# Layer 0's attention: weighing between the next batch's raw scores, and batch 0's inputs in transfers of their own

**Profile.** How to read it: one execution, slowest core, us unless ns; L and a number is a source line. 1 busy time by engine, 2 the same in 40 slices (tenths; PEclk the granted TensorE clock), 3 DMA queues, 4 the chain that set the end, 5 groups by cost and what they waited for, 6 DMA issues and landing times.

```text
span 516.2 us, 7733 instructions
## 1 busy us (share of the span) xinstructions
PE 384.6 (75%) x2678; PEld 301.5 (58%) x2679; DVE 370.4 (72%) x1494; ACT 170.2 (33%) x332; POOL 46.5 (9%) x70
## 2 busy tenths in 40 slices
PE   2663879879788634566645639999999998459997
PEld 2541646546457523334532237989889897458886
DVE  2689672887713449999967975738889779988961
ACT  2242335163251251222317024453555352011141
POOL 2029000000000000000000001520010000101110
PEclk9956857759559775555667678999999999859999
DMA  5151000000008223000021000000000000000001
GB/s 138 31 181 42 1 1 0 2 1 1 1 0 258 71 108 86 1 1 1 16 56 14 5 0 2 2 0 1 1 1 2 1 1 1 0 2 0 1 11 30
DMA packets 14806, 13.85 MB, mean 27 GB/s; under 512 B 2666, under 2 KB 11440, under 8 KB 14768
## 3 DMA queue, kind: packets, MB, share of 16 engines
q1 hardware_dynamic: 13928, 12.83, 8.4%
q10 hardware_dynamic: 840, 0.53, 0.6%
HBM read 10.07 MB, written 2.16 MB: 24 GB/s over the span
## 4 chain that ended last, share of the span: by engine, by line
PE 49%; DVE 38%; ACT 4%; issue 4%; DMA 3%; ACTq 1%; POOL 0%; SPq 0%; DVEq 0%
PE PS L841 11%; PE PS L829 11%; DVE Z L1507 5%; DVE Z L1349 4%; DVE Z L1501 4%; DVE Z L1499 3%; ACT big L1105 3%; PE PS L568 3%; PE PS L895 2%; PE PS L634 2%; DVE y L1298 2%; PE PS L946 2%; DVE weff L1453 1%; DVE junk L1591 1%; DVE qk L1418 1%
## 5 line engine op out<-in xcount | busy, mean ns | idle before, releaser
L1237 ACT ACTIVATE Z<-PS,b1c 128x256 f32<-128x256 f32 x128 | 53.7, 471 | 49.5 <-PE PS L829 48.8
L841 PE MATMUL PS<-big,Z 128*128 128x128 f32 x512 | 62.7, 276 | 0.0
L829 PE MATMUL PS<-yT,big 128*128 128x256 f32 x256 | 61.0, 381 | 1.9 <-ACT yT L1037 1.9
L841 PEld LDWEIGHTS PS<-big,Z 128*128 128x128 f32 x512 | 61.1, 192 | 1.7
L829 PEld LDWEIGHTS PS<-yT,big 128*128 128x128 f32 x256 | 46.2, 190 | 7.9 <-ACT yT L1037 2.8
L1304 DVE SCALAR_TENSOR_TENSOR x<-PS,gate,x 128x256 f32<-128x256 f32 x24 | 11.6, 482 | 44.2 <-PE PS L600 25.1
L1037 ACT ACTIVATE Z<-PS 128x512 fp32r<-128x512 f32 (+3 forms) x36 | 18.5, 526 | 74.3 <-PE PS L541 40.2
L1349 DVE TENSOR_REDUCE Z<-PS 128x4 f32<-128x1024 f32 x32 | 37.9, 1217 | 5.6 <-PE PS L534 5.4
L444 POOL TENSOR_TENSOR rstd<-veps,halfc 128x2 f32<-128x2 f32 x16 | 11.1, 695 | 301.2 <-DVE veps L1290 301.2
L1507 DVE TENSOR_TENSOR_SCAN Z<-Z,Dw 128x17 f32<-128x17 f32 x158 | 30.6, 194 | 6.4 <-DMA Dw<-dD 6.4
L1298 DVE TENSOR_SCALAR y<-x,mv,rstd 128x128 f32<-128x128 f32 x64 | 24.4, 492 | 10.7 <-POOL rstd L444 9.7
(11 more groups left out here) (307 smaller groups left out, 802.4 us busy)
## 6 DMA issues: line engine op xcount, KB each, us to landing
big<-in_L_ffn_W SPq DMA_DIRECT2D x1, 2048.0 KB
dD<-Dun SPq DMA_DIRECT2D x1, 816.0 KB, 3.8
Dw<-dD SPq DMA_DIRECT2D x1, 663.0 KB
x<-in_x SPq DMA_DIRECT2D x1, 512.0 KB, 4.2
cx<-in_ctx SPq DMA_DIRECT2D x1, 512.0 KB, 5.5
ads<-in_L_ffn_W SPq DMA_DIRECT2D x8, 64.0 KB
We<-in_L_ffn_We SPq DMA_DIRECT2D x1, 512.0 KB
f<-in_L_ffn_w SPq DMA_DIRECT2D x2, 256.0 KB
```

Of the source, the lines that this page charges most:

```text
L829: mm = pe.matmul(PS[:, 2 + 2 * (n % 2) + c // 2, (c % 2) * S:(c % 2 + 1) * S], w1[:, e, c * P:(c + 1) * P], yT[:, b, :], start=True, stop= ...
L841: mm = pe.matmul(PS[:, 6 + n % 2, t * D:(t + 1) * D], hT[:, CH * (n % 2) + c, t * P:(t + 1) * P], w2[:, e, c, :], start=(c == 0), stop=(c ...
L1237: last = act.activation(hT[:, CH * (n % 2) + c, :], PS[:, 2 + 2 * (n % 2) + c // 2, (c % 2) * S:(c % 2 + 1) * S], ACT.Relu, bias=b1c[:, e ...
```

**Timings so far.**

| what | value |
|---|---|
| time, median of 3 | 517.77 us (517.16 to 521.16) |
| profiled execution, time | 518.05 us |
| its span | 516.2 us |
| granted clock of PE, mean | 0.792 |
| PE busy | 384.6 us (75%) |
| DVE busy | 370.4 us (72%) |
| ACT busy | 170.2 us (33%) |
| POOL busy | 46.5 us (9%) |

**Task.**

```python
x = x + tanh(g_xattn[0]) * attention16heads(ln(x), ctx, W_q, W_k, W_v, W_o, b_o)      # layer 0
x = x + tanh(g_ffn[0]) * adapter(ln(x), sum_k weights[k] * W[ids[k]], b)
x = x + tanh(g_xattn[1]) * dtw_align(ctx, ln(x))                                      # layer 1
... # mixture of 8 experts; layers 2 and 3
```

**Modification.** Five things are changed. (1) x and the context come as batch 0 and the rest; W_q and W_k come over ACT's own queue; the adapter's ids come early. The context of batches 1 to 3 is transposed between batch 0's raw scores. (2) `weigh` is cut in halves: the first stays in its place, the other three go between the next batch's raw scores, and `back`, `turn` and `finish` move to later steps. (3) The next batch's projections are ordered head group by head group, with the adapter behind the first; layer norm 2 comes one batch later. (4) POOL fills its tables while DVE splits batch 0's q and k, and no longer splits the context: ACT and PE do that in layer 1, by copies to bf16 and products with minus the identity. (5) DVE's squares of the context move from ahead of the first projection to batch 0's end, and its constants from there to layer 1, ahead of the scan; PE turns the adapter's sum (`weff`) in batch 1.

```diff
 @@ loads (SP, ACT)
-            sp.dma_start(x[:], xin).then_inc(s["ld_x"], 16)
-            sp.dma_start(cx[:], cin).then_inc(s["ld_cx"], 16)
+            sp.dma_start(x[:, 0:T], xin[:, 0:T]).then_inc(s["ld_x"], 16)
+            sp.dma_start(cx[:, 0:T], cin[:, 0:T]).then_inc(s["ld_c0"], 16)
+            sp.dma_start(spl[:], a["t_split"]).then_inc(s["ld_q0"], 16)
...
+            sp.dma_start(cx[:, T:], cin[:, T:]).then_inc(s["ld_cx"], 16)
...
+            sp.dma_start(x[:, T:], xin[:, T:]).then_inc(s["ld_x1"], 16)
...
+            act.dma_start(wq[:], a["L0_xattn_W_q"]).then_inc(s["ld_q0"], 16)
+            act.dma_start(wk[:], a["L0_xattn_W_k"]).then_inc(s["ld_q0"], 16)
 @@ POOL
-            rstds(0)
-
-            pool.memset(yzd[:], 0.0).then_inc(s["padded"], 1)
+            inv_std(0, 0)
+            pool.wait_ge(s["ln_y"], 1)
+            pool.wait_ge(s["cst_v"], 1)
             pool.memset(Dun[:, 0:LAGMAX, :], BIG).then_inc(s["padded"], 1)
             pool.memset(Dun[:, LAGMAX + H:ROWS, :], 0.0).then_inc(s["padded"], 1)
+            pool.memset(sc[:], 0.0).then_inc(s["padded"], 1)
...
+            pool.memset(yzd[:], 0.0).then_inc(s["padded"], 1)
+            for b in range(1, B):
+                inv_std(0, b)
...
-            for k in range(T):
-                own(pool.tensor_copy(c3[:, 0, k], halves[k]))
...
-            pool.tensor_copy(c3[:, 2], crem).then_inc(s["c3_s"], 1)
 @@ PE
-            def weigh(b, jp):
-
-                for jj in range(2):
+            def weigh(b, jp, *halves_):
+
+                for jj in halves_:
...
             for b in range(B):
-                pe.wait_ge(s["q0_s"], NJ * (b + 1))
                 for n in range(8):
+                    if b == 0 and 2 <= n < 5:
+                        if n == 2:
+                            pe.wait_ge(s["ld_cx"], 32)
+                            turn_context(0)
+                        turn_context(n - 1)
+                    if b == 1 and n == 1:
+                        norms()
+                        pe.wait_ge(s["weff_s"], 1)
+                        pe.transpose(PS[:, 6, S:S + P], weff[:], ident[:]).then_inc(s["weffT_p"], 1)
+                    if b and n == 1:
+                        weigh(b - 1, 0, 1)
                     if b and n == 2:
+                        if b >= 3:
+                            pe.wait_ge(s["ln_yT"], nth_T(2, b - 3))
+                        pe.wait_ge(s["st_e"], 4 * b)
+                        weigh(b - 1, 1, 0)
+                    if b and n == 3:
+                        weigh(b - 1, 1, 1)
+                    if b and n == 5:
                         back(b - 1)
...
-                weigh(b, 0)
-                if b:
-                    adapt(b - 1)
...
+                if b >= 2:
+                    ln_T(2, b - 2)
+                weigh(b, 0, 0)
                 pe.wait_ge(s["st_e"], 4 * b + 4)
                 if b + 1 < B:
-                    project(b + 1)
-                weigh(b, 1)
-                if b:
-                    pe.wait_ge(s["x1"], b)
-                    ln_T(2, b - 1)
+                    project(b + 1, 0)
+                    if b:
+                        adapt(b - 1)
+                    for j in range(1, NJ):
+                        project(b + 1, j)
+                    values(b + 1)
 @@ DVE
-            norm(0, 0)
-            v.wait_ge(s["cxT_s"], 3)
-            own(v.tensor_tensor(sqc[:, 0], cxT[:, :, 0:H], cxT[:, :, 0:H], ALU.mult))
-            v.tensor_tensor(sqc[:, 1], cxrT[:], cxrT[:], ALU.mult).then_inc(s["sqc_s"], 1)
-            v.wait_ge(s["ld_w0"], 112)
+            v.wait_ge(s["ld_q0"], 48)
...
+                    if b >= 2 and j == 0:
+                        adapted(b - 2)
...
-                    adapted(b - 1)
+                    else:
+                        normalised(b - 2)
```

More of the change, by code:

```diff
@@ L78 @@
 POS = {b: n for n, b in enumerate(LAST)}
-GROUPS = ([[(0, b)] for b in range(B)] + [[(L, b)] for b in range(B) for L in (1, 2)] + [[(3, b)] for b in range(B)]
+FIRST = [(0, b) for b in range(B)] + [(1, 0), (1, 1), (2, 0), (1, 2), (2, 1), (2, 2), (1, 3), (2, 3)]
+GROUPS = ([[g] for g in FIRST] + [[(3, b)] for b in range(B)]
           + [[(4, 0)], [(4, 1)], [(5, 0)], [(4, 2)], [(5, 1)], [(4, 3)], [(5, 2)], [(5, 3)], [(6, 0)], [(6, 1)],
              [(6, 2)], [(7, 0)], [(6, 3)], [(7, 1)], [(7, 2)], [(7, 3)]])
-ORDER = ([(0, b) for b in range(B)] + [(L, b) for b in range(B) for L in (1, 2)] + [(3, b) for b in range(B)]
+ORDER = (FIRST + [(3, b) for b in range(B)]
          + [(4, 0), (4, 1), (5, 0), (4, 2), (5, 1), (4, 3), (5, 2), (5, 3), (6, 0), (6, 1), (6, 2), (7, 0),
             (6, 3), (7, 1), (7, 2), (7, 3)])
-ORDER_T = ([(0, 0)] + [o for b in range(B + 1) for o in ((0, b + 1), (1, b - 1), (2, b - 1)) if 0 <= o[1] < B]
+ORDER_T = ([(0, 0), (0, 1), (0, 2), (1, 0), (0, 3), (1, 1), (2, 0), (1, 2), (2, 1), (2, 2), (1, 3), (2, 3)]
            + [(3, 0), (3, 1), (3, 2), (5, 0), (3, 3), (5, 1), (5, 2), (5, 3), (6, 0), (6, 1), (6, 2), (7, 0),
@@ L155, in build @@
         identb = sb("identb", [P, P], BF16); twob = sb("twob", [P, P], BF16)
-        minus = sb("minus", [P, P])
+        minus = sb("minus", [P, P]); minusb = sb("minusb", [P, P], BF16)
         ones = sb("ones", [P, P])
@@ L214, in build @@
         sqc = Y[:, 0:ND * B * H].rearrange("p (k b s) -> p k b s", k=ND, b=B)
-        crem = Y[:, B * S:2 * B * S].rearrange("p (k b d) -> p k b d", k=T, b=B)
         dsum = Y[:].rearrange("p (c s) -> p c s", c=W)
@@ L277, in build @@
         dD = nc.dram_tensor("dD", (P, ROWS * W1C), F32, kind="Internal").ap()
-        names = """ln_mv ln_rstd ln_y ln_T ln_yT ld_x ld_cx ld_w0 ld_gate ld_ids ld_ads ld_mix ld_moe ld_l2 ld_l3 ld_tab cst cst_v ld_lane
+        names = """ln_mv ln_rstd ln_y ln_T ln_yT ld_x ld_x1 ld_c0 ld_cx ld_q0 ld_w0 ld_gate ld_ids ld_ads ld_mix ld_moe ld_l2 ld_l3 ld_tab cst cst_v sel_s ld_lane
             own_dve own_dp own_pool lg_s gates padded
@@ L284, in build @@
             bb_s sqc_s aa_p aa_s dist_p bbk_s dsq d_s d_w d_w2 d_pad d_r0 d_r1 d_r2 df_p rl_s sg_s cd_p codes codes_e cl_r clT_p ct_s cs_r
-            last_s last_r mv_s xn_p V_s dV_p g_s g_r e_s e_p vr_s vr_p hl_s lo_s p_s ex_p x2 c3_s
+            last_s last_r mv_s xn_p V_s dV_p g_s g_r e_s e_p vr_s vr_p hl_s lo_s p_s ex_p x2 c3_p c3_s
             b1_s wt_s wtT_p wtT_s b2_p b2_s mm1_p mm1_s mm2_p mm2_s x3
@@ L304, in lnbank @@
             if L < 4:
-                return {0: 7, 1: 6, 2: 6, 3: 0}[L]
+                return {0: 7, 1: 6, 2: 5 if b < 2 else 6, 3: 0}[L]
             return {5: 1 if b < 2 else 0, 6: bank6(b), 7: banks7(b)[0]}[L]
@@ L325, in span @@
             return slice(min(b for _, b in g) * T, (max(b for _, b in g) + 1) * T)
+        halves = (cx[:].rearrange("p (b t) d -> p b t d", t=T)[:, :, 0, :], cxr[:])
         @block.sync
@@ L331, in _ @@
             cin = a["ctx_1024"].rearrange("b (t p) d -> p (b t) d", p=P)
-            sp.dma_start(x[:], xin).then_inc(s["ld_x"], 16)
-            sp.dma_start(cx[:], cin).then_inc(s["ld_cx"], 16)
+            sp.dma_start(x[:, 0:T], xin[:, 0:T]).then_inc(s["ld_x"], 16)
+            sp.dma_start(cx[:, 0:T], cin[:, 0:T]).then_inc(s["ld_c0"], 16)
+            sp.dma_start(spl[:], a["t_split"]).then_inc(s["ld_q0"], 16)
+            sp.dma_start(wv[:], a["L0_xattn_W_v"]).then_inc(s["ld_w0"], 16)
+            sp.dma_start(idsb[:], a["L0_ffn_ids"][None, :]).then_inc(s["ld_ids"], 16)
+            sp.dma_start(cx[:, T:], cin[:, T:]).then_inc(s["ld_cx"], 16)
             sp.dma_start(cxr[:], a["ctx_back"].rearrange("b p d -> p b d")).then_inc(s["ld_cx"], 16)
-            for dst, nm in ((wq, "W_q"), (wk, "W_k"), (wv, "W_v"), (wo, "W_o")):
-                sp.dma_start(dst[:], a["L0_xattn_" + nm]).then_inc(s["ld_w0"], 16)
-            sp.dma_start(spl[:], a["t_split"]).then_inc(s["ld_w0"], 16)
             sp.dma_start(selc[:], a["t_sel"]).then_inc(s["ld_w0"], 16)
[L339 to L345, removed]
+            sp.dma_start(wo[:], a["L0_xattn_W_o"]).then_inc(s["ld_w0"], 16)
             sp.dma_start(rows[0:1, 0, :], a["L0_xattn_b_o"][None, :]).then_inc(s["ld_w0"], 16)
[L347 to L350, removed]
+            sp.dma_start(x[:, T:], xin[:, T:]).then_inc(s["ld_x1"], 16)
             sp.dma_start(wB[:], a["L0_ffn_weights"][None, :].partition_broadcast(P)).then_inc(s["ld_mix"], 16)
@@ L359, in _ @@
                 sp.dma_start(adb[k:k + 1, :], a["L0_ffn_b"][bass.ds(i, 1), :]).then_inc(s["ld_ads"], 16)
+            for n, nm in enumerate(("g_xattn", "g_ffn")):
+                sp.dma_start(gate[:, 4 * n:4 * n + 4],
+                             a[nm][None, :].partition_broadcast(P)).then_inc(s["ld_gate"], 16)
+            sp.dma_start(onesz[:], a["t_onesz"]).then_inc(s["ld_lane"], 16)
+            sp.dma_start(lane0[:], a["t_lane0"]).then_inc(s["ld_lane"], 16)
+            sp.dma_start(lastsel[:], a["t_lastsel"]).then_inc(s["ld_lane"], 16)
+            sp.dma_start(prob[:], a["t_prob"]).then_inc(s["ld_lane"], 16)
```

(226 more changed lines are left out.)

**Predicted.** The prediction placed the whole gain in layer 0's loop over four batches, with later layers keeping their order. Its terms, -5, -9, twice -4 and about +1 us, sum to -21 us: 497 us, range 488 to 507.

**Effect.** The kernel now needs 4.4% less time.

The kernel takes 496.0 us (median; 495.46 to 496.41), against 518.03 us for the kernel before, measured beside it. The ratio is 0.9564, 95% interval 0.9522 to 0.9605: 22 us less. The profiled span falls from 516.2 to 493.3 us, and the mean granted clock rises from 0.792 to 0.820.

A forecast was written before the change was run, and what follows sets the result against it.

The forecast's parts named there:

- The start: Layer 0 up to the first projection: that projection near 7.5 us instead of 13.98, fills costing part; -5 us in all.
- the charge for GpSimd's fills: Layer 0's opening: GpSimd's fills now run beside DVE's first work and cost part of the gain; no separate size given.
- Batch 0 to 1: Layer 0, batch 1's projection at 52.11 us: context splitting leaves GpSimd, PE stops waiting for the adapter sum; -9 us.
- Batches 1 to 3: Layer 0, last exponential to raw scores, 13.7 us: about 7 us leaves the line, 3 us given back; twice -4 us.
- The charge: Layer 0's raw scores, batches 1 to 3: weighings placed between them use PE's insufficient idle time; 3 us given back.
- The end: End of layer 0's loop and the constants moved to before the scan: a cost of about +1 us.
- The way to slower: Raw scores: weighing halves at slow clock each delay DVE's maxima about 3 us; +27, 523 us; slower by over 1%: 0.02.

**Why the prediction was right, and where its terms missed.**

The time was forecast at 497 us (488 to 507) and came at 496.0. **The main cause lies in layer 0, in three places.** GpSimd no longer holds DVE between batch 0 and batch 1: with GpSimd's work alone moved in the old kernel, the step between these batches took 30.7 us instead of 39.6. The weighing stands between the next batch's raw scores: with it put back alone, the new kernel took 505.3 us instead of 496.0. And the first projection starts 6.7 us sooner: with the inputs whole again it started 2.45 us later, and the kernel took 499.9 us. The order of the projections was not put back by itself, so what it is worth alone is not shown.

The forecast was made of four terms. They are judged here by stretches between the second turns of each batch's maxima by PE, in the profiled runs. That the sum came so near is partly luck: the terms missed by 2.6, 1.6, 0.8 and 1.6 us, two to either side.

**The start, forecast at -5 us, gave -7.6.** The first projection was put near 7.5 us and came at 7.30. What failed is the charge for GpSimd's fills running beside DVE's first work. The one operation of DVE that they held visibly was a cast, 1.68 us where the old order has it at 0.42, and the pair of qk operations beside them took 0.87 us as ever. From the first projection to batch 0's second turn the new kernel takes 17.9 us, not more than the old one but less (18.8); DVE's two waits for raw scores there, 0.60 and 0.44 us, are gone. Of the 6.7 us by which the first projection came sooner, the separate transfers are 2.45 (it began at 9.75 us with the inputs whole); the rest is work taken off ahead of it.

**Batch 0 to 1, forecast at -9 us, gave -10.6.** The reason held: DVE was slow there because GpSimd was busy, not because PE turned the adapter's sum ahead of the projections. With that turn left in place and GpSimd moved, six normalisations fell from 6.2 to 1.6 us, the adapter's sum from 7.8 to 2.7, and batch 1's first projection came at 43.2 us instead of 52.1. The prediction read two normalisations as four to eight times as slow as elsewhere, by 0.6 to 0.9 us for two; two take 0.61 us there, and the 0.87 us is for four, so 5.16 us is over eight times. The run with GpSimd moved gained only about 5 us in all. It lost 3.3 us of its lead in batch 3's tail: 1.6 ahead of the first distances, where the context's split now held DVE, and 1.8 in these distances, at a lower granted clock whose cause is not shown. In the new kernel ACT and PE make the split during layer 1, and from the last copies of layer norm 2 ahead of the distances to the end the two kernels differ by 0.1 us.

**Batches 1 to 3, forecast at twice -4 us, gave -4.9 and -2.3; the sum is close, but by two errors that cancel.** The prediction took 7 us off the line between the last exponential and the raw scores, by letting weighing, adapter and layer norm 2 mostly leave it. The line lost 4.6 us in the one batch and 3.6 in the other. Half of the weighing in line (1.6 and 1.7 us) and 7.05 us of DVE's adapter update, layer norm 2 and qk did leave it. But PE's projections, which had run beside that work of DVE, now stand on the line themselves (4.3 and 5.2 us), and the adapter's products stayed (1.5 us). The prediction then charged 3 us for the weighing among the raw scores. The stretch of raw scores went from 13.0 to 12.8 us in the one batch and from 12.6 to 14.0 in the other. The charge did not reckon with PE's clock: its granted clock there was 0.94 and 0.81, against 0.68 and 0.70 before. With the weighing put back alone, the line was 3.5 to 3.9 us longer in each of three batches, while their raw-score stretches took 41 us in sum in either kernel. Moving layer norm 2 back in front of qk alone gave times between 495.8 and 499.0, so that part of the change can't be told from nothing.

**The end, forecast at +1 us, cost 2.6.** The distances of batches 0 and 2 took 5.17 us at a granted clock of 0.67 instead of 3.52 at 1.00, and two copies of layer norm 2 (0.56 us) now stand just ahead of them. Why the clock was lower is not shown: with the weighing put back, or with the inputs whole, the same products took 3.51 us.

The way to slower, each half of a weighing holding DVE's maxima by 3 us, did not come: among the raw scores a half took 1.00 us, and even in the line, at the lower clock, 1.86. (With its 27 us the forecast of 497 would be 524, not 523.)

**What to carry to other kernels.**

Work that waits for no one is best put where TensorE would otherwise idle between another engine's steps: here it fills the gap, and the stretches around it ran at a higher mean clock. Before taking work off a line, ask what runs beside it and will stand on the line next; here it was the projections. Before an operation of DVE is called slow, look at what GpSimd does at that moment, and move that to where DVE reads PSUM or does nothing. A forecast that sums to the right time can hold two wrong terms; check it by stretches between landmarks that every iteration has.

**What the runs showed of the hardware.**

**GpSimd holds DVE for whole instructions.** In the old kernel, DVE's accumulations of the adapter's sum end one for one with GpSimd's instructions. The chain of waits there:

```profile
44.37 1.21 DVE weff L1453
...
46.77 1.07 DVE weff L1453
...
47.87 2.18 DVE weff L1453
...
50.07 1.08 DVE weff L1453
...
51.17 0.36 DVE weff L1453
```

GpSimd's timeline in the same stretch, and its fills before it:

```profile
37.76 3.51 POOL L453 MEMSET yzd<- 128x4096 f32 x1
41.21 0.52 POOL L454 MEMSET Dun<- 128x510 f32 x1
41.68 0.52 POOL L455 MEMSET Dun<- 128x510 f32 x1
...
46.65 1.04 POOL L468 CAST c<-Y 128x1024 bf16<-128x1024 f32 x1
47.77 2.12 POOL L470 TENSOR_TENSOR Y<-Y,c 128x1024 f32<-128x1024 f32 x1
49.96 1.04 POOL L472 CAST c<-Y 128x1024 bf16<-128x1024 f32 x1
```

An accumulation takes 0.36 us when GpSimd is done, and otherwise as long as the instruction beside it: 2.18 beside 2.12, 1.08 beside 1.04. One normalisation took 4.58 us there, through the large fill and those behind it. The Trainium skill, "SBUF — State Buffer", section "SBUF: two separate sides", calls the port pair that DVE and GpSimd share an exclusive lock held for a whole instruction, taken by DVE's operations in a two-port mode or, against a GpSimd operation that reads SBUF, with two SBUF inputs. The trace agrees for the accumulations (two SBUF inputs) beside GpSimd's casts and subtractions, which read SBUF, and for a pair of qk operations with one input from PSUM beside the new kernel's fills, which read nothing: it stayed at 0.87 us.

**TensorE's clock rose where more products stood.** After the exponentials, PE's products ran at a granted clock of 0.50, the lower of its two levels (1.2 GHz of 2.4). With the weighing put back alone, 32 products of it took 3.57 us there, and 1.86 us at the end of the projections, where 0.97 was granted. In the new kernel each raw-score stretch of batches 1 to 3 holds 48 products of the weighing that it lacks with the weighing put back. Their mean granted clocks were 0.87, 0.94 and 0.81 against 0.69, 0.60 and 0.70, and they took 41 us in sum in either kernel. The Trainium skill, "TensorE: Matmul & The Clock Gate", section "What's actually happening", says that the lower clock is the default and that activity releases it; the three stretches agree. That the products would cost the stretches nothing in sum was not expected.

The clock also differs where the order of the work does not. With the inputs whole, the one traced run kept the lower clock (0.51) through batch 2's projections, and the step from batch 1 to 2 took 34.0 us instead of 28.4. The first distances took 3.51 us at 1.00 in that run and 5.17 at 0.67 in the new kernel.
